# Two attention layers with expert branches: layer one's value products in float32, without low parts, and its closing work in another order

**Trace summary.** One profiled execution on the slowest core, in us unless ns is written; L12 is line 12 of the kernel. 1 busy time (PEld: TensorE's weight loads), 2 busy tenths in 40 slices (PEclk: granted clock), 3 DMA queues, 4 the chain that ended last, 5 costly groups with the idle time before them and its releaser, 6 DMA issues.

```text
span 165.3 us, 3497 instructions; the slowest of 8 cores (158.7 to 165.3 us)
## 1 busy us (share of the span) xinstructions
PE 132.6 (80%) x1428; PEld 64.8 (39%) x1428; DVE 97.3 (59%) x224; ACT 84.8 (51%) x124; POOL 46.8 (28%) x55
## 2 busy tenths in 40 slices
PE   6479997994988988399999879428698579997970
PEld 2154443441323435034444435212476326563430
DVE  0678999917053664255652741967856885794243
ACT  3067867680468885609675646330136745453400
POOL 7500026200277186407257085101113100000000
PEclk9959999999999999969999999956999999998796
DMA  4989999999999999813100304000000000000001
GB/s 132 261 205 363 338 288 317 357 341 329 254 318 285 304 356 410 335 43 127 65 4 4 127 0 131 0 0 0 0 0 6 0 0 4 4 0 4 0 0 63
DMA packets 5647, 23.85 MB, mean 144 GB/s; under 512 B 896, under 2 KB 1152, under 8 KB 3968
## 3 DMA queue, kind: packets, MB, share of 16 engines
q1 hardware_dynamic: 4464, 17.87, 34.0%
q0 software_dynamic: 1168, 5.77, 10.3%
HBM read 24.42 MB, written 1.31 MB: 156 GB/s over the span
## 4 chain that ended last, share of the span: by engine, by line
PE 41%; DVE 22%; DMA 21%; issue 5%; POOL 4%; ACT 2%; SPq 2%; DVEq 0%; POOLq 0%
DMA w_exp<-in_w_exp,spare_at 12%; DMA slots<-in_w_qkv 7%; PE psBW L1494 6%; PE psS L1189 5%; DVE qs L1055 5%; PE psO L1351 4%; PE psS L1243 3%; PE psS L1248 3%; PE psBW L1189 3%; PE psBW L1255 2%; DMA ffn<-y_rows,slot_at 2%; PE psBW L1478 2%; DVE w_qkv L765 2%; PE psT L1203 2%; PE psO L1189 2%
## 5 line engine op out<-in xcount | busy, mean ns | idle before, releaser
L1055 DVE TENSOR_REDUCE qs<-psS 128x2 f16<-128x512 f32 (+1 forms) x48 | 26.8, 603 | 27.6 <-PE psS L1248 27.6
L537 POOL TENSOR_TENSOR p_lo<-p,p_hi 128x1536 f16<-128x1536 f32 (+1 forms) x8 | 22.7, 2833 | 24.9 <-PE psO L1330 22.2
L1494 PE MATMUL psBW<-w_exp,slots 128*32 128x512 f32 x128 | 17.8, 639 | 2.9 <-DMA w_exp<-in_w_exp,spare_at 2.9
L674 ACT ACTIVATE qmT<-psT 128x512 f16<-128x512 f16 (+1 forms) x16 | 7.8, 488 | 15.7 <-PE psT L1203 15.5
L570 ACT ACTIVATE w_qkv<-slots 128x1024 f16<-128x1024 f32 x11 | 11.6, 1052 | 7.3 <-DMA slots<-in_w_qkv 7.3
L765 DVE SCALAR_TENSOR_TENSOR w_qkv<-slots,w_qkv 128x1024 f16<-128x1024 f32 x11 | 13.4, 1219 | 1.3 <-ACT w_qkv L570 1.3
L689 ACT ACTIVATE p_hi<-psBW 128x1536 f16<-128x1536 f32 x8 | 11.6, 1448 | 4.4 <-PE psBW L1255 4.4
L683 ACT ACTIVATE p<-psBW 128x1024 f32<-128x1024 f32 x8 | 8.2, 1023 | 10.3 <-PE psBW L1255 10.3
L1243 PE MATMUL psS<-mask_qk,identb 128*128 128x256 bf16 x48 | 9.6, 283 | 4.6 <-DVE qs L1055 3.8
L697 ACT ACTIVATE p<-psBW 128x1536 f32<-128x1536 f32 x8 | 11.6, 1453 | 1.9 <-POOL p_lo L537 1.9
L509 POOL DMA_INDIRECT w_exp<-in_w_exp,spare_at x7 | 7.2, 1025 | 15.2 <-issue 15.1
(11 more groups left out here) (223 smaller groups left out, 271.5 us busy)
## 6 DMA issues: line engine op xcount, KB each, us to landing
w_exp<-in_w_exp SPq DMA_DIRECT2D x8, 1024.0 KB, 17.5
slots<-in_w_qkv SPq DMA_DIRECT2D x6, 512.0 KB, 11.8
slots<-in_w_o SPq DMA_DIRECT2D x4, 512.0 KB
slots<-in_w_q SPq DMA_DIRECT2D x2, 512.0 KB
y_rows<-y SPq DMA_DIRECT2D x4, 256.0 KB
x<-in_x SPq DMA_DIRECT2D x1, 512.0 KB, 4.2
slots<-in_w_kv SPq DMA_DIRECT2D x1, 512.0 KB
slots<-in_bias SPq DMA_DIRECT2D x1, 256.0 KB
```

The lines of the kernel that those rows point to most:

```text
L537: pool.tensor_tensor(p_lo[:, 0:w], exact_place(x)[:, 0:w], high_place(x)[:, 0:w], ALU.subtract).then_inc(s["p_lo"], 1)
L1055: dve.tensor_reduce(q[:, tile, first + u % 2:first + GROUP:2, MAXROW], psS[:, u % 2, 0:2 * w].rearrange("p (h k) -> p h k", h=2), AX.X, AL ...
L1494: last_ = pe.matmul(ps[UNIT * j:UNIT * (j + 1), :], sortedT[:, c, UNIT * u:UNIT * (u + 1)], w_exp[:, w, 512 * c:512 * (c + 1)], start=c == ...
```

**Timings so far.**

| what | value |
|---|---|
| time, median of 3 runs (lowest, highest) | 179.05 us (165.0, 179.16) |
| the profiled execution's own time, and its span | 167.02 us, 165.3 us |
| span of the eight cores | 158.7 to 165.3 us |
| busy: TensorE, VectorE, ScalarE, GpSimd | 80%, 59%, 51%, 28% of the span |
| p_lo subtractions on GpSimd | 8, mean 2833 ns |
| exponentials of a turn on ScalarE, f16 and float32 | 1448 ns and 1453 ns each |
| weight split on VectorE, 128x1024 | 1219 ns each |
| four float32 transposes of 128x128 in the chain of waits | 0.44 us |
| granted clock of TensorE at 60-66, 70-76.9, 76.9-83.3, 105-118 us | 1.00, 0.76, 1.00, 0.74 |
| share of DMA at 50-60, 60-66, 66-70, 70-76.9 us | 1.02, 0.99, 0.88, 0.31 |

**Reference program.**

```python
# x: 4 sequences x 256 rows x 512; both attentions have 32 heads of 16; everything is float32
xn = _layernorm(x)
s = layer0_attention(xn)            # rope, causal softmax(q k / 4) v, then @ wo.T
g = _silu(layer0_experts(xn))       # 8 experts, each row goes to the one its gate ranks first
x = x + s * g
xn = _layernorm(x)
s = layer1_attention(xn)            # 8 key/value heads shared by 32 query heads, biases, then @ w_dense.T
g = _silu(layer1_lora_experts(xn))  # top 2 of 4
x = x + s * g

# in layer0_attention
probs = jax.nn.softmax(scores.astype(jnp.float32), axis=-1).astype(xq.dtype)
out = jnp.einsum('bhqk,bkhd->bqhd', probs, xv).reshape(B, T, C)
return out @ wo.T
```

**Change tried.** Layer one's values are kept in one float32 tile with a column of ones, and the probabilities in one float32 tile for even and one for odd turns. The f16 exponential, the low parts of the probabilities and of the values, and with them two of three value products, are gone; each product that is left has float32 on both sides. Layer one's closing products are cut at other places: the second row tile's first half runs beside turn seven (counted from 0), the first tile's wholly behind the turns. The bias of the experts comes after the last turn's outputs, tanh becomes a job of its own, and one of the two gates moves in front of the second weighing. The splits of the last three weight pieces move into layer two's first turns, the bias' split and the spare experts' places from in front of the turns to beside the first. The keep-warm products in turn seven, and five of those behind the turns, are gone.

```diff
@@ -125,7 +124,7 @@
         qs = [sb(f"qs{l}", [P, QT[l], HEADS, BLK], F16) for l in range(2)]
         ks0, ks1 = sb("ks0", [P, TILES, HEADS, BLK], F16), sb("ks1", [P, TILES, KV_HEADS, 2, BLK], F16)
         ks = [ks0[:], ks1[:].rearrange("p t h r k -> p t (h r) k")]
-        vs0 = sb("vs0", [P, TILES, HEADS, VW], F16)
+        vs32 = sb("vs32", [P, TILES, HEADS, HD + 1])
 
         qT = [sb(f"qT{i}", [P, PAIRS, SEQ], F16) for i in range(2)]
         kT = [sb(f"kT{i}", [P, PAIRS, SEQ], F16) for i in range(2)]
@@ -143,10 +142,9 @@
         p32 = sb("p32", [P, 4 * 512])
 
         rot, cosx = p32, p32[:, W_QKV1:2 * W_QKV1]
-        p_hi = [sb(f"p_hi{i}", [P, 3 * 512], F16) for i in range(2)]
-        p_lo = sb("p_lo", [P, 3 * 512], F16)
-
-        v32 = p_hi[0][:].bitcast(F32).rearrange("p (t h v) -> p t h v", t=TILES, h=KV_HEADS)
+        p_odd = sb("p_odd", [P, 3 * 512])
+
+        v32 = p_odd[:, 0:TILES * KV_HEADS * 3 * HD].rearrange("p (t h v) -> p t h v", t=TILES, h=KV_HEADS)
         ones32 = sb("ones32", [P, 3 * HD])
         recip = sb("recip", [P, TILES, GROUP])
         attn = [sb(f"attn{l}", [P, QT[l], P]) for l in range(2)]
@@ -249,7 +247,7 @@
             return max([k + 1 for k in range(i) if SLOT_OF[k] == SLOT_OF[i]], default=0)
 
 
-        split_by = [until["bias"] + k for k in (0, 0, 1, 2, 3, 4, 4, 5, 6)]
+        split_by = [until["bias"] + k for k in (-1, 0, 1, 2, 3, 4, 4, 5, 5)]
 
         class Pieces:
             count = 0
@@ -301,29 +299,29 @@
         start = [("norm0", 0), ("norm0", 1), W[1], ("turn", 0, 0), W[2], ("turn", 0, 1), ("keep_warm", 8), W[5], ("flags",), ("rows",), ("proj", 0, 0, 0), ("small", 0), ("choose", 0), W[6],
                  ("proj", 0, 1, 0), ("stack", 0, 0, 0), W[7], ("proj", 0, 0, 1), ("stack", 0, 1, 0), ("proj", 0, 1, 1), ("rank",),
                  ("stack", 0, 0, 1), ("proj", 0, 0, 2), ("stack", 0, 1, 1), ("proj", 0, 1, 2)]
-        lead = [("chosen",), ("sort", 0), ("sort", 1), ("sort", 2), ("sort", 3), W[8], ("spare_at",)]
-        beside0 = [[[U[0][0]], [U[0][1]], [("spare", 2)]],
+        lead = [("chosen",), ("sort", 0), ("sort", 1), ("sort", 2), ("sort", 3)]
+        beside0 = [[[U[0][0]], [U[0][1]], [("spare_at",), ("spare", 2)]],
                    [[U[1][0]], [], []],
                    [[U[1][1]], [], [("spare", 3)]],
                    [[("keep_warm", 4)], [], []],
                    [[U[2][0]], [], []],
                    [[U[2][1]], [], []],
                    [[U[3][0]], [U[3][1]], []],
-                   [[("keep_warm", 4)], [("bias", 1)], [("back",), ("out0", 1)]],
-                   [[], [], [("gate", 1), W[N - 1], ("out0", 0)]],
-                   [[], [("bias", 0)], [("gate", 0), W[N]]],
-                   [[], [], []]]
-        between = [("clear_values",), ("out0_rest", 1), ("out0_rest", 0), ("keep_warm", 5), ("weigh", 1), ("resid", 1), ("var", 1), ("weigh", 0), ("norm1", 1), ("resid", 0), ("var", 0),
+                   [[("out0", 1)], [], [("back",)]],
+                   [[], [], []],
+                   [[], [("bias", 1)], [("bias", 0)]],
+                   [[], [("tanh", 1), ("tanh", 0), ("gate", 1)], []]]
+        between = [("clear_values",), ("out0_rest", 1), ("out0", 0), ("out0_rest", 0), ("weigh", 1), ("resid", 1), ("var", 1), ("gate", 0), ("weigh", 0), ("norm1", 1), ("resid", 0), ("var", 0),
                    ("turn", 1, 1), ("keep_warm", 6), ("norm1", 0), ("proj", 1, 1, 0), ("turn", 1, 0), ("stack", 1, 1, 0), ("proj", 1, 1, 1),
                    ("proj", 1, 0, 1), ("stack", 1, 1, 1), ("stack", 1, 0, 1), ("queries", 0),
                    ("proj", 1, 1, 2), ("keys", 0), ("small", 1), ("stack", 1, 1, 2), ("choose", 1)]
 
-        beside1 = {0: [(6, "keys", 1), (0, "queries", 1)], GROUPS - 2: [(0, "gates")], GROUPS: [(3, "mid"), (1, "delta")]}
+        beside1 = {0: [(6, "keys", 1), (0, "queries", 1), (0, *W[N - 2])], 1: [(0, *W[N - 1])], 2: [(0, *W[N])], GROUPS - 2: [(0, "gates")], GROUPS: [(3, "mid"), (1, "delta")]}
         end = [(2, "out1"), (2, "add")]
 
 
         bank_of = [psW, psS[:, 0, :], psS[:, 1, :], psB[:, 0, :], psB[:, 1, :], psB[:, 2, :], psO[:], psT[:]]
-        OFF_PE = ("clear_values", "rows", "spare_at", "spare", "back", "norm0", "flags", "norm1", "weigh", "var", "gate", "gates", "add", "weights", "stack", "resid", "choose")
+        OFF_PE = ("tanh", "clear_values", "rows", "spare_at", "spare", "back", "norm0", "flags", "norm1", "weigh", "var", "gate", "gates", "add", "weights", "stack", "resid", "choose")
 
         def on_pe(x):
             return x[0] not in OFF_PE
@@ -336,6 +334,9 @@
             for x in jobs:
                 if x[0] in ("out0", "out0_rest"):
                     out.append((out0_bank(x[1]), *x))
+                    continue
+                if x[0] == "bias":
+                    out.append(((3, 1)[x[1]], *x))
                     continue
                 if x[0] in ("pass", "sort"):
                     out.append((0 if x[0] == "pass" else (3, 4, 5, 0)[x[1]], *x))
@@ -393,17 +394,9 @@
         def exact_place(x):
 
             at, w = (0, 3 * 512) if x.layer == 0 else (2 * 512 * (x.group % 2), 2 * 512)
+            if x.layer == 0 and x.group % 2 == 1:
+                return p_odd[:]
             return p32[:, at:at + w]
-
-        def high_place(x):
-
-            return p_hi[x.group % 2][:]
-
-        SHARED = (GROUPS - 2, GROUPS - 1)
-
-        def low_share(x):
-
-            return 3 * 512 if x.n not in SHARED else 3 * 512 // 2
 
         def oT_place(x, k):
 
@@ -498,7 +491,7 @@
                     rms(1, t, t + 1, done(1, t))
                 elif kind == "clear_values":
 
-                    pool.wait_ge(s["pv"], GROUPS - 1)
+                    pool.wait_ge(s["pv"], GROUPS)
                     pool.memset(v32, 0.0).then_inc(s["v_zero"], 1)
                 elif kind == "spare":
                     g, = at
@@ -528,20 +521,9 @@
                     dst, src, low = stacks(l, t, part), stacked(l, part, lo, hi), (2 if part == 1 else 1) * HD
                     pool.tensor_tensor(dst[..., low:low + HD], src, dst[..., 0:HD], ALU.subtract).then_inc(s[f"qk_lo{l}"], 1)
 
-            def low_parts(x):
-                w = low_share(x)
-
-                pool.wait_ge(s["p32"], x.n + 1)
-                if x.n:
-                    pool.wait_ge(s["pv"], x.n)
-                pool.tensor_tensor(p_lo[:, 0:w], exact_place(x)[:, 0:w], high_place(x)[:, 0:w],
-                                   ALU.subtract).then_inc(s["p_lo"], 1)
-
             def run0(these, jobs):
                 turn, count, jobs, ahead = in_flight(these, jobs)
                 for k in range(count):
-                    if turn(k - 1) is not None:
-                        low_parts(turn(k - 1))
                     for x in sum(jobs[k], []) if k < len(jobs) else []:
                         job(*x)
 
@@ -595,7 +577,7 @@
                     elif l == 0:
 
                         act.wait_ge(s["v_ps"], t + 1)
-                        act.activation(vs0[:, t, :, 0:HD], heads(ps, 0, 512), ACT.Copy, scale=OUT).then_inc(s["v_hi0"], 1)
+                        act.activation(vs32[:, t, :, 0:HD], heads(ps, 0, 512), ACT.Copy, scale=OUT).then_inc(s["v_hi0"], 1)
                     elif part == 1:
 
                         act.wait_ge(s["proj1"], PROJ1[t, part][0] + 1)
@@ -639,7 +621,7 @@
 
                     act.wait_ge(s["r_bias"], 1)
                     act.activation(r_exp[:], logits[1][:, 0, 0:LORA], ACT.Exp, bias=r_bias[:, 0:1]).then_inc(s["r_exp"], 1)
-                elif kind == "gate":
+                elif kind == "tanh":
                         t, = at
 
                         act.wait_ge(s["ffn_in"], done(1, t))
@@ -673,7 +655,7 @@
                 act.wait_ge(s["t2"], x.n + 1)
                 act.activation(qmT[:, :, 0:P * QT[x.layer]], turned_queries(x.layer), ACT.Copy).then_inc(s["qm_t"], 1)
 
-            def softmax(x, part):
+            def softmax(x):
                 n = x.n
                 src = scores_place(x).rearrange("p a n -> p (a n)")
                 if x.layer == 1:
@@ -681,19 +663,11 @@
                     act.wait_ge(s["st"], n + 1)
                     act.wait_ge(s["pv"], max(GROUPS, n - 1))
                     act.activation(exact_place(x), src, ACT.Exp, scale=1.0 / HD).then_inc(s["p32"], 1)
-                elif part == 0:
+                else:
 
                     act.wait_ge(s["st"], n + 1)
                     if n > 1:
                         act.wait_ge(s["pv"], n - 1)
-                    act.activation(high_place(x), src, ACT.Exp, scale=HD ** -0.5).then_inc(s["p_hi"], 1)
-                else:
-                    if n:
-
-                        act.wait_ge(s["p_lo"], n)
-                    if n > SHARED[0]:
-
-                        act.wait_ge(s["p_lo_rest"], sum(m < n for m in SHARED))
                     act.activation(exact_place(x), src, ACT.Exp, scale=HD ** -0.5).then_inc(s["p32"], 1)
 
             def chunk_hi(x):
@@ -710,16 +684,16 @@
```

(72 more changed lines are left out.)

**Forecast.** TensorE was taken as the limit from 69.24 us to the last turn, the gain being the tail. Sum: 3.6 - 7.4 + 0.7 + 1.2 - 1.0 = -2.9 us against 165.0; predicted 162.0 us, 8 chances in 10 for 157.0 to 168.0.

**Effect.** The kernel now needs 8.5% more time.

| what | before | changed |
|---|---|---|
| time | 167.68 us median of 10 runs (lowest 165.0) | 181.56 us median of 10 runs (lowest 179.3) |
| profiled execution, its span | 167.02 us, 165.3 us | 179.67 us, 177.9 us |
| mean granted clock of the eight cores | 0.93 to 0.96 | 0.89 to 0.91 |

The changed kernel takes 1.085 times as long, 95% interval 1.078 to 1.093: slower by some 14 us, where 3 us less were forecast.

A forecast was written before the change was run, and what follows sets the result against it.

The forecast's parts named there:

- The price of a record: Layer one's float32 value products on TensorE: 75 ns a record, 24 records, 1.8 us a turn, 0.9 us more than before.
- Four exposed turns: Layer one's turns after the wait for expert weights, where TensorE is the limit: longer value products add 3.6 us.
- The clock: Behind the wait at 69 us, where the clock was 0.76 for 6.9 us: a shorter wait recovers about 1 us.
- The tail's gain: From layer one's last transposed scores to the weighing of its output: 8.0 us in place of 15.4, 7.4 less.
- The wait for expert weights: Until 69.24 us TensorE has 2.87 us idle, so the first two turns' value products grow at no cost.
- The two smaller losses: In layer two: a gate before the first normalised row, 0.7 us, and a split between early maxima, 1.2 us.
- the strongest way to slower: Records cost 110 ns: values 2.6 us a turn, middle 6.9 us longer, tail saves 5.7, no clock gain, 168.1 us.

**Why the prediction was wrong.**

The main cause: layer one's value products, twelve float32 ones of 17 columns a turn in place of 36 f16 ones, take 2.65 us of TensorE at full clock where the 36 took 0.92, and they stand in TensorE's own list between the query transposes and the transposed scores of every turn, so nearly all of it moves the end. With those products alone put into the kernel before, in its old order, it took 185.89 us against some 170.4 us. With everything else of the change and three f16 products for each float32 one, it took 164.31 us against the same 170.4.

Where the time came from, by four points of the slowest core's trace: the start of the third round of expert products, the last of layer one's transposed scores, the first product of layer two, and the end of the span. "Nine f16" is the changed kernel with nine f16 products for each float32 one, which fill the same time at full clock; "three f16" has three, as many as the kernel before.

| us | to the expert products | to the last scores | to layer two | to the end |
|---|---|---|---|---|
| before | 69.24 | 27.65 | 22.00 | 46.41 |
| changed | 71.17 | 36.56 | 22.43 | 47.74 |
| three f16 | 70.15 | 27.43 | 15.77 | 49.25 |
| nine f16 | 75.55 | 33.24 | 19.49 | 49.02 |

- **The price of a record was the step that failed first.** The prediction took a float32 record (half of a product) to be 75 ns, from the longer weight load in the trace, 161 against 96 ns. It measured 2.65 / 24 = 110 ns. The trace of before had a nearer row, four float32 transposes of 128x128 in 0.44 us, 110 ns each; the prediction used it for its case to the slower side. They move 128 columns and the values 17, at the same 110 ns, so the number of columns does not set the price here; that the weight load does fits, but no run changed the weights alone. Four exposed turns at 1.73 us more each are 6.9 us, not 3.6. The Trainium skill, in "TensorE: Matmul & The Clock Gate", section "Weight-path perf modes — Fast Weight Load (FWL) and DoubleRow", says that a load of 128 weights goes the fast way only where the type isn't float32. By that rule the f16 products keep the fast way and the float32 ones lose it; the trace agrees in direction, 25.4 ns against 110 ns from one start to the next.
- **The clock was forecast to give back 1 us and took time instead.** The idle time at 69 us did shrink from 2.87 us to none. But the clock stood at 0.50 at 79.0 to 81.5 us, behind float32 values and without idle time before it, and over 76 to 98 us its mean was 0.88 in the slowest core and 0.87 to 0.92 in all eight; nine f16 products of the same length left it at 0.95 to 1.00. Against nine f16 products the slowest core is 36.56 - 33.24 = 3.3 us longer in the turns and 22.43 - 19.49 = 2.9 us longer in the tail. One core is a poor sample of this: on the mean of the eight cores the turns took 35.6 against 34.2 us and the tail 23.5 against 19.5, which is 1.4 and 4.0 us. So the clock cost some 5 to 6 us against these f16 products. Against the kernel before, the turns grew by 8.9 us, 6.9 of it by the products and 2.0 beyond them. In the tail a float32 record doubles with the lower clock, 110 to 217 ns, so the last turn's values took 5.2 us, where 108 f16 products went from 2.7 to 3.0 us. That keep-warm products were left out isn't the reason: with three f16 products and the same ones left out, all eight cores stood at 1.00 over 76 to 96 us.
- **The tail's gain was there with f16 products and was spent with float32 ones.** Without low parts, the gather's wait behind GpSimd and the splits ahead of the last outputs, the prediction counted 8.0 us from the end of the last scores to the weighing, 7.4 less than before: 3.6 us for the last two turns' values and 4.4 for the rest. The changed kernel took 15.3 us (108.06 to 123.35). The values were 8.9 of them, 3.7 and 5.2, and the rest 6.4. The rest was miscounted mainly between the last values and the transposes: 0.65 us counted, 1.8 measured (118.19 to 120.00), as the four bias products of the experts stand there in TensorE's list. With three f16 products the stretch took 8.05 us (97.90 to 105.95), the 8.0 of the count, and that is luck: values of 1.9 us in place of 3.6, and 6.2 us for the rest in place of 4.4. To layer two's first product the table has 22.00, 15.77 and 22.43, so float32 puts 6.7 us back, 3.7 by its length and 2.9 by the clock.
- **The wait for expert weights absorbed less than all.** The prediction held the first two turns' growth for free. That growth is 3.5 us against 2.87 us of idle, and with the clock down twice, at 51.8 to 52.5 us (0.50) and 68.7 to 71.2 us (0.51), the third round began 1.9 us later. The 2.87 us were also a feature of the slowest core: three other cores of the kernel before waited there for 0.4 to 1.5 us, and four not at all.
- **The two smaller losses fit and are untested.** A gate in front of layer two's first normalised row and a split between its early maxima were put at 0.7 and 1.2 us. From the weighing to the end of the span the changed kernel takes 54.6 us (123.35 to 177.9) and the kernel before 52.7, 1.9 us more. That this is those two and not the clock is not shown: the chain of waits has the split, with 1.13 us at 146.54, but neither was tried alone.

Together: 1.9 + 8.9 + 0.4 + 1.3 = 12.6 us between the spans of the two slowest cores. The case named as the strongest way to slower, 110 ns a record and 168.1 us, had the right price and still fell short by 11 us: it held the clock at full speed and the first turns for free, and it counted 9.7 us for the tail that took 15.3.

What stays open: why the clock falls behind float32 values and mostly not behind f16 ones of the same length. No run here separates their number format from the number of products. Nor are float32 values the only thing that it falls behind: in the slowest core of the changed kernel it stood at 0.50 from 51.8 us, before the first of them, and with nine f16 products the slowest core's mean was 0.87 over 54 to 64 us, where gaps cut its first turn's products.

**What to carry to other kernels.**

A product of few columns is not priced by its columns: three f16 products cost 77 ns here and one float32 product of the same shape 220 ns, both at 2.4 GHz, so fewer instructions in a wider type can be the dearer choice. Price a new form by the nearest row of that type and that weight size, not by latency differences, and price it at both clocks, since the change can move the clock too. Work taken from other engines (33 us of ScalarE and GpSimd here) pays only where the chain of waits runs through it, which was the tail. And look at all cores before a wait or a clock of the slowest one is taken for the kernel's.

**What the runs showed of the hardware.**

- A float32 product of 128x128 weights by 17 columns leaves two records, 110 ns each at 2.4 GHz and 217 ns each at 1.2 GHz.
- f16 products of 17 columns hardly follow the clock: from the first start to the next engine work, 108 took 2.7 us at 1.00 and 3.0 us at 0.50, and 36 took 0.92 and 1.04 us. The Trainium skill, in "TensorE: Matmul & The Clock Gate", section "Wait — 56ns, not 53.3ns?", puts about 25 ns as the least from one start to the next however few the columns; the trace agrees, with 25.4 ns at 2.4 GHz, and adds 28 to 29 ns at 1.2 GHz.
- With 108 products in a row for the first time, four of eight cores show five gaps of 0.3 to 0.5 us put to issue, over 2 us in sum, and none in the later turns. The other four show one gap of 2.7 to 3.8 us instead, in the scores. No run shows their cause.
